# One wide GpSimd operation per step in the last bodies, and ScalarE in place of GpSimd for the small operations of the last normalisation

## The chip, the core and the metric

One core of one Trainium2 chip runs the program. The metric is the device time of one execution in microseconds (us), the median of a few runs; lower is better.

## The reference, cut to what matters

The input is 8 sequences of 512 rows, 128 features each. A four-headed attention stage gives `h`. Then `h` is normalised and goes through three parallel things whose results are added to `h`:

```
new   = tanh(xin[t] + state @ W_res.T);  state = 0.95*new + 0.05*state     # 512 steps, one after the other
ssm   = A_bar[t]*ssm + B_bar[t]                                            # a linear recurrence, 512 steps
gate  = sigmoid(x @ W_gate.T + b_gate)
h     = h + readout(state)*gate + readout(ssm)*(1 - gate)
readout(s) = gelu(layernorm(s) @ W_ro.T + b_ro)
h     = h + ffn(layernorm(h))
```

With the shapes and inputs given here, the last stage comes down to `h + layernorm(h)`: one row's mean and variance, and `out = h*(1 + r) - mean*r` with `r = (var + eps)^-0.5`. That is the "last normalisation" of this text.

## The kernel before, in words

The 512 steps of the tanh recurrence are a chain through all engines, and the kernel is built around it: everything else is placed by hand between the steps. A body is 16 steps; there are 32 bodies. In one step ScalarE takes the pre-activation from PSUM and writes `y16` (L749, half precision), `y` in full precision (L752) and the kept share `kp` (L754). VectorE forms the two **low parts**, `y_lo` (L1222) and `kp_lo` (L1229 in the last bodies); TensorE multiplies `y16`, `kp` and then the low parts into the next pre-activation (L1695 to L1710). The next step's L749 can only start when the matmul of `kp_lo` (L1710) is done. Every engine works through its own instructions strictly in the order written.

In the last seven bodies (25 to 31) the attention is finished and the **readout** of 32 tiles of 128 rows is woven in, one tile per **round** of four steps, in a software pipeline. This text calls the four steps of a round u0 to u3 and the round `n`; round `n` begins `4*n` steps after body 25 does. In round `n` these things happen for different tiles:

- TensorE: `read_one` at u1, u2, u3 for tile n and at u0 for tile n-1; the one at u1 waits until VectorE has scaled tile n-2.
- ScalarE: sums of squares of tile n-1 at u0 and u1 (L879), one-column means (L872), at u2 `gelu` of tile n-2 (L868), at u3 the final `norm` of tile n-4 (L861). Once per body, at u2 of its second round, it also moves the states of the body before (L768).
- GpSimd: at u0 `gated` and `blend` of tile n-3 (L593, L597); at u2 `r_var` and `r_dev` of tile n-1 (L604, L607), then the four small operations of the last normalisation of tile n-3 (L615 variance plus eps, L617 the power, L620 one plus it, L621 minus mean times it); at u3 `difference` and `base` of tile n-2 (L630, L631). `difference`, `base`, `gated` and `blend` are the four wide ones, 128x128.
- VectorE: after the low parts, a recurrence scan at even steps (`recur`, L1503, from body 29 on in two halves, L1497 and L1500) and its input at odd steps (`feed_scaled`, L1486); the scale of tile n-2's second half at u0 and of tile n-1's first half at u3 (L1458), which needs `r_dev`; and at u1 the statistics of tile n-3 (L1531 and L1534), which need `blend`. At some steps there is a scan over the states too (L1334, L1342).

After body 31 there is no recurrence left; eight more rounds (`rest_of_readouts`, `alone=True` in the code) finish the readout. There VectorE does the wide operations itself (L1509 to L1517).

Counting semaphores tie the engines: `h2_ready` counts blends, `ln_stats` statistics, `ln_pow_ready` powers, `ln_dev_ready` finished small operations, `kp_lo_ready` VectorE's second low part.

Of the kernel before, what the change touches and what calls it, by code (L numbers as in the profile page):

```python
# [24 lines left out]
ALU = mybir.AluOpType  # L25
# [5 lines left out]
P = 128  # L31
# [5 lines left out]
STEPS = 16  # L37
# [23 lines left out]
def build(nc, x, w_wall, w_mats, w_rows, out):  # L61
    ctx = ExitStack()
    with ctx:
        def sb(name, shape, dt=F32):
            return ctx.enter_context(nc.sbuf_tensor(name, shape, dt))
# [116 lines left out]
        r_dev = sb("r_dev", [P, 2, 2])  # L182
        ln_st = sb("ln_st", [P, 6])
        ln_mv = sb("ln_mv", [P, 2, 2])
        ln_small = sb("ln_small", [P, 2, 3])
        ssm = keep[:, 0:SSM_LEN].rearrange("p (m q n) -> p m q n", m=NH, q=NQ + 1)
        r_pre = k32[:, 0:4 * P].rearrange("p (e r n) -> p e r n", e=2, r=2)
        r_act = k32[:, 512:512 + 4 * P].rearrange("p (e r n) -> p e r n", e=2, r=2)
# [113 lines left out]
        ln_var_ready = sem("ln_var_ready")  # L302
        ln_pow_ready = sem("ln_pow_ready")
        ln_dev_ready = sem("ln_dev_ready")
        r_out = sem("r_out")
        out_done = sem("out_done")
        halves_moved = sem("halves_moved")
# [166 lines left out]
        def _(pool):  # L474
# [110 lines left out]
                    tiles_at(work, p, i + AHEAD)  # L585

            def readout(u, n, e, active, alone=False):
                def blend_ends(j):
                    now = h_of(j)
                    if j == FULL:  # L590
                        pool.wait_ge(halves_moved, 16 * 8)
                    pool.wait_ge(r_diff_ready, j + 1)
                    g.tensor_tensor(r_diff, r_diff, gate_of(j), ALU.mult  # L593
                                    ).then_inc(r_blend, 1)
                    pool.wait_ge(r_blend, j + 1)
                    pool.wait_ge(r_base_ready, j + 1)
                    g.tensor_tensor(now, r_base, r_diff, ALU.add).then_inc(h2_ready, 1)  # L597

                if 3 in active and u == 0 and n <= IN_SCAN:
                    blend_ends(n - 3)  # L600
                if 1 in active and u == 2:
                    j = n - 1
                    pool.wait_ge(r_squared, 2 * j + 2)
                    g.tensor_tensor(r_var[:, :], r_ss[:, 1 - e, :], r_eps[:, :], ALU.add).then_inc(r_var_ready, 1)  # L604
                    pool.wait_ge(r_var_ready, j + 1)
                    pool.wait_ge(readout_scaled, j - 1 + TWO_FREE)
                    g.tensor_tensor(r_dev[:, 1 - e, :], r_var[:, :], minus_half[:, :].to_broadcast([P, 2]), ALU.pow  # L607
                                    ).then_inc(r_dev_ready, 1)
                if 3 in active and u == 2:
                    j = n - 3  # L610
                    s = 1 - e
                    pool.wait_ge(ln_stats, j + 1 + FREE)
                    if j > 1:
                        pool.wait_ge(r_out, j - 1)
                    g.tensor_tensor(ln_small[:, s, 0:1], ln_mv[:, s, 1:2], eps_col[:, :], ALU.add).then_inc(ln_var_ready, 1)  # L615
                    pool.wait_ge(ln_var_ready, j + 1)
                    g.tensor_tensor(ln_small[:, s, 1:2], ln_small[:, s, 0:1], minus_half[:, :], ALU.pow  # L617
                                    ).then_inc(ln_pow_ready, 1)
                    pool.wait_ge(ln_pow_ready, j + 1)
                    g.tensor_tensor(ln_small[:, s, 0:1], ln_small[:, s, 1:2], ones[:, 0:1], ALU.add)  # L620
                    g.tensor_scalar(ln_small[:, s, 2:3], ln_mv[:, s, 0:1], ln_small[:, s, 1:2], minus_one[:, :], ALU.mult, ALU.mult  # L621
                                    ).then_inc(ln_dev_ready, 1)
                if 2 in active and u == 3 and not alone:
                    j = n - 2
                    now = h_of(j)
                    if j == FULL:
                        pool.wait_ge(halves_moved, 16 * 8)
                    pool.wait_ge(r_gelu, j + 1 + TWO_FREE)
                    pool.wait_ge(h2_ready, j + TWO_FREE)
                    g.tensor_tensor(r_diff, r_act[:, e, 0, :], r_act[:, e, 1, :], ALU.subtract).then_inc(r_diff_ready, 1)  # L630
                    g.tensor_tensor(r_base, r_act[:, e, 1, :], now, ALU.add).then_inc(r_base_ready, 1)  # L631

            pool.wait_ge(h_ready, NT)
            pool.wait_ge(gate_scaled, NT)
# [9 lines left out]
        def _(act):  # L644
# [211 lines left out]
            def readout(u, n, e, active, alone=False):  # L856
                def norm(j, s):
                    act.wait_ge(ln_dev_ready, j + 1 + TWO_FREE)
                    if j == FULL:
                        act.wait_ge(halves_moved, 16 * 8)  # L860
                    a_.activation(gate_of(j),  # L861
                                  h_of(j), ACT.Identity,
                                  scale=ln_small[:, s, 0:1], bias=ln_small[:, s, 2:3]).then_inc(r_out, 1)

                def gelu(j):
                    act.wait_ge(readout_scaled, j + 1 + TWO_FREE)
                    act.wait_ge(h2_ready, j - 1 + TWO_FREE)
                    a_.activation(r_act[:, e, :, :], r_pre[:, e, :, :], ACT.Gelu).then_inc(r_gelu, 1)  # L868

                def mean_of(j, r, e):  # L870
                    act.wait_ge(read_piece, j * 4 + 2 * r + 2 + EIGHT_FREE)
                    a_.activation(r_mean[:, e, r:r + 1], PS[:, read_banks(j, e) + r, 3 * P:3 * P + 1], ACT.Copy).then_inc(r_mean_ready, 1)  # L872

                def spread_of(j, r, e):
                    act.wait_ge(r_mean_ready, 2 * j + r + 1)
                    if j > 1:
                        act.wait_ge(r_var_ready, j - 1)
                    pairs = PS[:, read_banks(j, e) + r, 0:NH * P].rearrange("p (m n) -> p m n", m=NH)
                    a_.activation(r_sq, pairs, ACT.Square, bias=r_mean[:, e, r:r + 1], accum_out=r_ss[:, e, r:r + 1]  # L879
                                  ).then_inc(r_squared, 1)  # L880

                if 1 in active and u == 0:
                    spread_of(n - 1, 0, 1 - e)
                if 1 in active and u == 1:
                    mean_of(n - 1, 1, 1 - e)
                    spread_of(n - 1, 1, 1 - e)
                if 2 in active and u == 2:
                    gelu(n - 2)
                if 0 in active and u == 3:
                    mean_of(n, 0, e)  # L890
                if 4 in active and u == 3:
                    norm(n - 4, e)
# [22 lines left out]
        def _(dve):  # L915
# [603 lines left out]
            def readout(u, n, e, active, alone=False):  # L1519
                if 0 in active and alone and u < NH:  # L1520
                    two_halves(1, NH * (n - SPLIT) + u)
                if 2 in active and u == 0 and alone:
                    if n > IN_SCAN:
                        scale_reads(n - 2, 0, e)
                    scale_reads(n - 2, 1, e).then_inc(readout_scaled, 1)
                if 3 in active and u == (2 if alone else 1):
                    j = n - 3
                    if j == FULL:
                        dve.wait_ge(halves_moved, 16 * 8)
                    dve.wait_ge(h2_ready, j + 1 + TWO_FREE)  # L1530
                    v.bn_stats(ln_st[:, :], h_of(j)).then_inc(ln_stat_a, 1)  # L1531
                    dve.wait_ge(ln_stat_a, j + 1)
                    dve.wait_ge(ln_dev_ready, j - 1 + TWO_FREE)
# [516 lines left out]
```

## Time and profile before

| what | value |
|---|---|
| three runs | 593.39, 593.71, 597.16 us; median 593.71 |
| the profiled execution | 593.23 us, of which the profile's span is 591.4 us |
| busy in the span | TensorE 94%, VectorE 87%, ScalarE 76%, GpSimd 35% |
| bodies 25 to 31 | 448.6 to about 569.2 us of the span |
| rounds 3 to 27 in them | 462.0 to 569.2 us |

A row of a timeline gives the start in us from the span's beginning, the duration in us, the engine, the line, the operation, what it writes and reads, a count, and sometimes how long the engine sat idle before it and what released it. PE is TensorE's matmul, DVE VectorE, ACT ScalarE, POOL GpSimd. Consecutive instructions of one engine overlap a little in their recorded durations.

### The profile page before, as it was taken

Reading aid. Unit: us, or ns where it says so; the run is one execution under the profiler, and the core shown is the slowest. Engines: PE = TensorE matmul, PEld = TensorE weight load, DVE = VectorE, ACT = ScalarE, POOL = GpSimd, SP = SyncE. Lnnn points to the kernel's source line nnn. Section 1 sums busy time; section 2 is a strip of 40 time slices with the busy share of each in tenths; the row PEclk is TensorE's granted clock in tenths of the full one; section 3 lists DMA queues with packets and bytes.
Section 4 is the critical chain, followed back from the end, with each engine's and each line's share of the span. In section 5 each row is a group of like instructions: output and inputs, shape, how many; then the busy total and the mean of one; then the engine's idle time right before and its main releaser. Section 6 shows DMA issues by size and latency. Waiting matters only on the chain.

```text
span 591.4 us, 28970 instructions
## 1 busy us (share of the span) xinstructions
PE 558.3 (94%) x11369; PEld 458.2 (77%) x11369; DVE 513.6 (87%) x2277; ACT 449.1 (76%) x2303; POOL 209.7 (35%) x442
## 2 busy tenths in 40 slices
PE   6899998999999999999999999999999999999972
PEld 2555554888888888888888887888898888998862
DVE  6799998899888888988999999999678888889975
ACT  4678986777788878878877787778678677777764
POOL 2458684111011101111110111011100799898886
PEclk8999999999999999999999999999999999999998
DMA  6000000000000000000000000000000300000001
GB/s 227 2 2 1 2 2 1 4 4 3 4 4 4 4 4 3 3 4 4 4 3 4 4 3 3 4 4 4 4 3 3 78 17 20 17 21 16 20 16 32
DMA packets 8632, 8.34 MB, mean 14 GB/s; under 512 B 944, under 2 KB 7088, under 8 KB 8496
## 3 DMA queue, kind: packets, MB, share of 16 engines
q1 hardware_dynamic: 8208, 5.51, 3.3%
q8 instruction: 89, 1.46, 1.1%
q10 hardware_dynamic: 288, 0.99, 0.6%
q14 instruction: 47, 0.39, 0.2%
HBM read 3.35 MB, written 2.10 MB: 9 GB/s over the span
## 4 chain that ended last, share of the span: by engine, by line
PE 65%; POOL 20%; DVE 7%; issue 4%; ACT 2%; DMA 1%; POOLq 0%; SPq 0%; ACTq 0%; DVEq 0%
PE PS L1695 21%; PE PS L1745 14%; POOL r_dev L607 4%; PE PS L1716 4%; PE PS L1706 3%; POOL ln_small L617 3%; DVE top L1097 3%; PE PS L1654 3%; PE PS L1644 2%; PE PS L1645 2%; PE PS L1582 2%; PE PS L1619 2%; PE PS L1710 2%; PE PS L1702 2%; POOL k L630 2%
## 5 line engine op out<-in xcount | busy, mean ns | idle before, releaser
L749 ACT ACTIVATE y<-PS 128x16 f16<-128x16 f32 x512 | 93.8, 183 | 100.7 <-PE PS L1710 93.0
L1745 PE MATMUL PS<-ballast,ident 128*128 128x440 f16 (+7 forms) x614 | 135.8, 295 | 0.0
L1695 PE MATMUL PS<-y_lo,res_hi 128*128 128x8 f16 x2048 | 127.6, 168 | 3.3 <-DVE y_lo L1222 1.9
L1695 PE MATMUL PS<-y,res_hi 128*128 128x8 f16 x2048 | 127.4, 168 | 0.8 <-ACT y L749 0.7
L1695 PEld LDWEIGHTS PS<-y,res_hi 128*128 128x128 f16 x2048 | 96.3, 96 | 39.3 <-ACT y L749 19.2
L1222 DVE TENSOR_TENSOR y_lo<-y_body,y 128x16 f16<-128x16 f32 x496 | 90.5, 182 | 41.3 <-ACT y_body L752 33.6
L1695 PE MATMUL PS<-y,res_lo 128*128 128x8 f16 x2048 | 123.4, 166 | 0.0
L523 POOL TENSOR_TENSOR small<-small,minus_half 128x2 f32<-128x2 f32 x32 | 25.7, 804 | 252.8 <-DVE y_lo L1222 251.4
L754 ACT ACTIVATE kp<-PS 128x16 f32<-128x16 f32 x512 | 98.5, 192 | 0.0
L1695 PEld LDWEIGHTS PS<-y_lo,res_hi 128*128 128x128 f16 x2048 | 86.3, 96 | 6.6 <-DVE y_lo L1222 4.7
L752 ACT ACTIVATE y_body<-PS 128x16 f32<-128x16 f32 x496 | 88.5, 178 | 0.0
L1097 DVE TENSOR_REDUCE top<-PS 128x1 f32<-128x512 f32 x128 | 86.8, 683 | 1.0 <-PE PS L1619 0.2
L1710 PE MATMUL PS<-kp_lo,carry_id 128*128 128x16 f16 x512 | 87.5, 171 | 0.0
L1695 PEld LDWEIGHTS PS<-y,res_lo 128*128 128x128 f16 x2048 | 87.4, 96 | 0.0
L1702 PE MATMUL PS<-kp,carry_id_top 128*128 128x16 bf16 x512 | 86.5, 169 | 0.0
L681 ACT ACTIVATE prob<-PS 128x512 f32<-128x512 f32 x128 | 79.5, 621 | 3.6 <-PE PS L1631 3.6
L690 ACT ACTIVATE prob_hi<-PS 128x512 f16<-128x512 f32 x128 | 79.3, 619 | 1.8 <-PE PS L1631 1.8
L1135 DVE TENSOR_TENSOR prob_lo<-prob,prob_hi 128x512 f16<-128x512 f32 x98 | 66.9, 684 | 0.0
L1226 DVE TENSOR_TENSOR kp_lo<-kp 128x16 f16<-128x16 f32 x384 | 64.4, 168 | 0.0
L1706 PE MATMUL PS<-ballast,ident 128*128 128x112 f16 x276 | 57.8, 209 | 0.0
L1702 PEld LDWEIGHTS PS<-kp,carry_id_top 128*128 128x128 bf16 x512 | 49.0, 96 | 0.0
L1710 PEld LDWEIGHTS PS<-kp_lo,carry_id 128*128 128x128 f16 x512 | 48.8, 95 | 0.0
(255 smaller groups left out, 1494.4 us busy)
## 6 DMA issues: line engine op xcount, KB each, us to landing
ys<-in_x SPq DMA_DIRECT2D x8, 256.0 KB, 8.3
out<-gate_all SPq DMA_DIRECT2D x24, 64.0 KB, 1.5
mats<-in_mats ACTq DMA_DIRECT2D x1, 709.0 KB, 5.3
last<-h_all SPq DMA_DIRECT2D x4, 128.0 KB, 2.7
last<-gate_all SPq DMA_DIRECT2D x4, 128.0 KB, 2.5
out<-last SPq DMA_DIRECT2D x16, 32.0 KB, 1.9
rows<-in_rows ACTq DMA_DIRECT2D x1, 257.5 KB, 7.5
wall<-in_wall SPq DMA_DIRECT2D x1, 256.0 KB, 5.1
```

Source lines behind the costliest of these rows:

```text
L681: one = a_.activation(prob[:, a, :], X[a], ACT.Exp, scale=e_of[j % B])
L690: a_.activation(prob_hi[:, a, :], X[a], ACT.Exp, scale=e_of[j % B]).then_inc(prob_ready, 1)
L749: a_.activation(y16[:, :].rearrange("p (m b) -> p m b", m=NH), pre, ACT.Tanh, scale=back).then_inc(y16_ready, 1)
L752: a_.activation(newest(t, i).rearrange("p (m b) -> p m b", m=NH), pre, ACT.Tanh, scale=back).then_inc(acted, 1)
L754: a_.activation(kp[:, :].rearrange("p (m b) -> p m b", m=NH), pre, ACT.Copy, scale=keep_scale).then_inc(kp_ready, 1)
L1097: v.reduce_max(top[:, a:a + 1], X[a], AX_X).then_inc(top_ready, 1)
L1222: v.tensor_tensor(y_lo[:, :], newest(t, i), y16[:, :], ALU.subtract).then_inc(lo_ready, 1)
L1695: t_.matmul(dst[:, m, :], wts[:, k, m * P:m * P + P], st[:, k * B:k * B + B], start=False, stop=False, skip_group_check=True)
L1702: t_.matmul(dst, carry_id_top[:, :], kp_hi, start=False, stop=False, skip_group_check=True)
L1706: t_.matmul(PS[:, t % 2, 0:zeros], ident16[:, :], ballast[:, 0:zeros], start=False, stop=False, skip_group_check=True)
L1710: t_.matmul(dst, carry_id[:, :], kp_lo[:, :].rearrange("p (m b) -> p m b", m=NH), start=False, stop=True, skip_group_check=True).then_inc( ...
L1745: t_.matmul(at[:, 0:size], ident16[:, :], ballast[:, 0:size], start=False, stop=True, skip_group_check=True)
```

## The change

GpSimd's four wide operations are spread over the round: `base` at u0, `gated` at u1, `blend` at u2 (all of tile n-3), `difference` of tile n-2 at u3. Each first waits for `kp_lo_ready` of its own step. `r_var` and `r_dev` stay at u2 and now come behind `blend`. Of the last normalisation GpSimd keeps the power alone, now at u1, one round later than before and behind `gated`. ScalarE does the others for tile n-4: the variance at u0, two one-column scalings at u2 ahead of `gelu`, the bias at u3 ahead of `norm`. VectorE's statistics move from u1 to u3, ahead of the scale of tile n-1. In the rounds after the last body the same small operations are ScalarE's, without the wait for low parts. `norm` itself stays in its place.

```diff
 GpSimd
+                def behind_low_parts():
+                    if not alone:
+                        pool.wait_ge(kp_lo_ready, FIRST_READ * STEPS + 4 * n + u + 2)
+                def difference_of(j):
+                    pool.wait_ge(r_gelu, j + 1 + TWO_FREE)
+                    pool.wait_ge(h2_ready, j + TWO_FREE)
+                    behind_low_parts()
+                    g.tensor_tensor(r_diff, r_act[:, e, 0, :], r_act[:, e, 1, :], ALU.subtract).then_inc(r_diff_ready, 1)
+                def base_of(j):
...
+                    behind_low_parts()
+                    g.tensor_tensor(r_base, r_act[:, 1 - e, 1, :], h_of(j), ALU.add).then_inc(r_base_ready, 1)
+                def gated_of(j):
                     pool.wait_ge(r_diff_ready, j + 1)
+                    behind_low_parts()
                     g.tensor_tensor(r_diff, r_diff, gate_of(j), ALU.mult).then_inc(r_blend, 1)
+                def blend_of(j):
                     pool.wait_ge(r_blend, j + 1)
                     pool.wait_ge(r_base_ready, j + 1)
+                    behind_low_parts()
+                    g.tensor_tensor(h_of(j), r_base, r_diff, ALU.add).then_inc(h2_ready, 1)
+                def norm_power(j):
+                    s = j % 2
+                    pool.wait_ge(ln_var_ready, j + 1)
+                    if j > 1:
+                        pool.wait_ge(ln_signed, j - 1)
+                    g.tensor_tensor(ln_small[:, s, 1:2], ln_small[:, s, 3:4], minus_half[:, :], ALU.pow).then_inc(ln_pow_ready, 1)
                 if 3 in active and u == 0 and n <= IN_SCAN:
-                    blend_ends(n - 3)
+                    base_of(n - 3)
+                if 3 in active and u == (0 if alone else 1) and n <= IN_SCAN:
+                    gated_of(n - 3)
+                if 3 in active and u == (0 if alone else 2) and n <= IN_SCAN:
+                    blend_of(n - 3)
+                if 4 in active and u == 1 and n <= IN_SCAN:
+                    norm_power(n - 4)
                 if 1 in active and u == 2:
...
-                if 3 in active and u == 2:
...                 (the four small operations of tile n-3)
+                if 3 in active and u == 2 and alone:
+                    norm_power(n - 3)
                 if 2 in active and u == 3 and not alone:
...                 (difference and base of tile n-2)
+                    difference_of(n - 2)
 ScalarE
+                def norm_var(j, s):
+                    act.wait_ge(ln_stats, j + 1 + FREE)
...
+                    a_.activation(ln_small[:, s, 3:4], ln_mv[:, s, 1:2], ACT.Identity, bias=eps_col[:, :]).then_inc(ln_var_ready, 1)
+                def norm_scales(j, s):
+                    act.wait_ge(ln_pow_ready, j + 1)
+                    a_.activation(ln_small[:, s, 0:1], ln_small[:, s, 1:2], ACT.Identity, bias=ones[:, 0:1])
+                    a_.activation(ln_small[:, s, 4:5], ln_small[:, s, 1:2], ACT.Copy, scale=-1.0).then_inc(ln_signed, 1)
+                def norm_bias(j, s):
+                    act.wait_ge(ln_signed, j + 1)
+                    a_.activation(ln_small[:, s, 2:3], ln_mv[:, s, 0:1], ACT.Copy, scale=ln_small[:, s, 4:5]).then_inc(ln_dev_ready, 1)
+                if 4 in active and u == 0 and n <= IN_SCAN:
+                    norm_var(n - 4, e)
+                if 4 in active and u == 2:
+                    norm_scales(n - 4, e)
                 if 2 in active and u == 2:
                     gelu(n - 2)
+                if 3 in active and u == 2 and alone:
+                    norm_var(n - 3, 1 - e)
+                if 4 in active and u == 3:
+                    norm_bias(n - 4, e)
 VectorE
-                if 3 in active and u == (2 if alone else 1):
+                if 3 in active and u == (2 if alone else 3):
...                 (statistics of tile n-3)
```

## Rows read from the trace of the kernel before

**Rows 1.** Chain of waits over rounds 3 to 27, its line of shares.
```profile
by line: POOL r_dev L607 16.6%; POOL ln_small L617 12.8%; issue 11.7%; POOL k L593 9.5%; POOL k L630 9.3%; POOL k L631 8.9%; POOL h_all L597 8.7%; POOL ln_small L621 7.3%; POOL ln_small L615 4.7%; POOL ln_small L620 4.6%; POOL r_var L604 4.
```

**Rows 2.** Busy time by stretch, rounds 3 to 27; clock, DMA share and GB/s come last.
```profile
461.99:569.22 107.23, 102.04 (x1815) 94.05 (x1814) 93.48 (x426) 80.89 (x506) 94.61 (x246) 1.00 0.09 23
```

**Rows 3.** Groups by line in that stretch: count, busy us, mean ns, idle before, releaser.
```profile
L1222 DVE TENSOR_TENSOR y_lo<-y_body,y 128x16 f16<-128x16 f32 x84 | 18.2, 217 | 5.7 <-ACT y_body L752 3.5
...
L607 POOL TENSOR_TENSOR r_dev<-r_var,minus_half 128x2 f32<-128x2 f32 x25 | 17.8, 713 | 2.0 <-POOL r_var L604 0.2
...
L1503 DVE TENSOR_TENSOR_SCAN keep<-keep,PS 128x128 f32<-128x128 f32 x31 | 14.5, 467 | 0.0
...
L617 POOL TENSOR_TENSOR ln_small<-ln_small,minus_half 128x1 f32<-128x1 f32 x25 | 13.8, 551 | 2.0
...
L621 POOL TENSOR_SCALAR ln_small<-ln_mv,ln_small,minus_one 128x1 f32<-128x1 f32 x24 | 8.4, 349 | 0.0
...
L1531 DVE BATCH_NORM_STATS2 ln_st<-h_all 128x6 f32<-128x128 f32 x24 | 7.0, 290 | 3.7 <-POOL h_all L597 2.9
...
L1500 DVE TENSOR_TENSOR_SCAN keep<-keep,PS 128x64 f32<-128x64 f32 x16 | 5.6, 347 | 0.6
...
L615 POOL TENSOR_TENSOR ln_small<-ln_mv,eps_col 128x1 f32<-128x1 f32 x25 | 5.4, 216 | 0.0
...
L1534 DVE BATCH_NORM_AGGREGATE ln_mv<-ln_st 128x2 f32<-128x6 f32 x25 | 4.6, 182 | 1.0
```

**Rows 4.** Timeline of one step u3 that nothing held up, and the next L749.
```profile
495.35 0.18 ACT L749 ACTIVATE y<-PS 128x16 f16<-128x16 f32 x1 [0.36 <-PE PS L1710]
...
495.64 0.18 DVE L1222 TENSOR_TENSOR y_lo<-y_body,y 128x16 f16<-128x16 f32 x1 [0.27 <-ACT y_body L752]
...
495.73 0.23 DVE L1229 SCALAR_TENSOR_TENSOR kp_lo<-PS,setup,kp 128x16 f16<-128x16 f32 x1
...
495.87 0.28 DVE L1486 SCALAR_TENSOR_TENSOR PS<-keep,PS 128x128 f32<-128x128 f32 x1
...
496.07 0.34 DVE L1458 SCALAR_TENSOR_TENSOR k<-PS,r_dev,ro_row 128x128 f32<-128x128 f32 x1
...
496.24 0.18 ACT L749 ACTIVATE y<-PS 128x16 f16<-128x16 f32 x1
```

**Rows 5.** Timeline, two places where VectorE and GpSimd start together.
```profile
492.41 0.50 DVE L1222 TENSOR_TENSOR y_lo<-y_body,y 128x16 f16<-128x16 f32 x1
492.42 0.46 POOL L630 TENSOR_TENSOR k<-k 128x128 f32<-128x128 f32 x1
...
569.12 0.42 DVE L1342 TENSOR_TENSOR_SCAN ys<-keep_halves,ys 128x128 f32<-128x128 f32 x1
569.13 0.39 POOL L620 TENSOR_TENSOR ln_small<-ln_small,ones 128x1 f32<-128x1 f32 x1
```

**Rows 6.** Timeline, a wide GpSimd operation and the independent small one behind it.
```profile
498.17 0.46 POOL L597 TENSOR_TENSOR h_all<-k 128x128 f32<-128x128 f32 x1
...
498.58 0.19 POOL L604 TENSOR_TENSOR r_var<-r_ss,r_eps 128x2 f32<-128x2 f32 x1
```

**Rows 7.** Timeline of ScalarE: a late gelu and the step behind it; a mean and a norm.
```profile
490.76 0.42 ACT L868 ACTIVATE k<-k 128x256 f32<-128x256 f32 x1
...
491.07 0.19 ACT L749 ACTIVATE y<-PS 128x16 f16<-128x16 f32 x1
...
571.27 0.17 ACT L872 ACTIVATE r_mean<-PS 128x1 f32<-128x1 f32 x1 [0.76 <-PE PS L1954]
...
571.34 0.49 ACT L861 ACTIVATE last<-last,ln_small 128x128 f32<-128x128 f32 x1
```

**Rows 8.** Timeline after the last body: end of a sum, the gelu, GpSimd's answer.
```profile
577.00 0.19 ACT L879 ACTIVATION_READ_ACCUMULATOR k<-PS,r_mean 128x1 f32 x1
577.09 0.40 ACT L868 ACTIVATE k<-k 128x256 f32<-128x256 f32 x1
...
577.27 0.19 POOL L604 TENSOR_TENSOR r_var<-r_ss,r_eps 128x2 f32<-128x2 f32 x1 [0.40 <-ACT k L879]
```

More of the change, by code:

```diff
@@ L184, in build @@
         ln_mv = sb("ln_mv", [P, 2, 2])
-        ln_small = sb("ln_small", [P, 2, 3])
+        ln_small = sb("ln_small", [P, 2, 5])
         ssm = keep[:, 0:SSM_LEN].rearrange("p (m q n) -> p m q n", m=NH, q=NQ + 1)
@@ L304, in build @@
         ln_dev_ready = sem("ln_dev_ready")
+        ln_signed = sem("ln_signed")
         r_out = sem("r_out")
@@ L587, in readout @@
             def readout(u, n, e, active, alone=False):
-                def blend_ends(j):
-                    now = h_of(j)
+                def behind_low_parts():
[6 more added lines that the diff above has]
+                    g.tensor_tensor(r_diff, r_act[:, e, 0, :], r_act[:, e, 1, :], ALU.subtract).then_inc(r_diff_ready, 1)
@@ L595, in blend_ends @@
                     pool.wait_ge(r_blend, j + 1)
                     pool.wait_ge(r_base_ready, j + 1)
-                    g.tensor_tensor(now, r_base, r_diff, ALU.add).then_inc(h2_ready, 1)
-                if 3 in active and u == 0 and n <= IN_SCAN:
-                    blend_ends(n - 3)
+                    behind_low_parts()
[5 more added lines that the diff above has]
+                        pool.wait_ge(ln_signed, j - 1)
+                    g.tensor_tensor(ln_small[:, s, 1:2], ln_small[:, s, 3:4], minus_half[:, :], ALU.pow
+                                    ).then_inc(ln_pow_ready, 1)
@@ L603, in readout @@
                     pool.wait_ge(r_squared, 2 * j + 2)
+                    pool.wait_ge(r_dev_ready, j + FREE)
                     g.tensor_tensor(r_var[:, :], r_ss[:, 1 - e, :], r_eps[:, :], ALU.add).then_inc(r_var_ready, 1)
@@ L608, in readout @@
                                     ).then_inc(r_dev_ready, 1)
-                if 3 in active and u == 2:
[L610 to L622, printed above, removed]
-                if 2 in active and u == 3 and not alone:
[L624 to L631, printed above, removed]
+                if 3 in active and u == 2 and alone:
+                    norm_power(n - 3)
+                if 2 in active and u == 3 and not alone:
+                    difference_of(n - 2)
             pool.wait_ge(h_ready, NT)
@@ L886, in readout @@
                     spread_of(n - 1, 1, 1 - e)
+                def norm_var(j, s):
+                    act.wait_ge(ln_stats, j + 1 + FREE)
+                    if j > 1:
+                        act.wait_ge(ln_pow_ready, j - 1)
+                    a_.activation(ln_small[:, s, 3:4], ln_mv[:, s, 1:2], ACT.Identity, bias=eps_col[:, :]).then_inc(ln_var_ready, 1)
[10 more added lines that the diff above has]
+                    norm_scales(n - 4, e)
                 if 2 in active and u == 2:
                     gelu(n - 2)
+                if 3 in active and u == 2 and alone:
+                    norm_var(n - 3, 1 - e)
+                if 4 in active and u == 3:
+                    norm_bias(n - 4, e)
                 if 0 in active and u == 3:
@@ L1530, in readout @@
                     dve.wait_ge(h2_ready, j + 1 + TWO_FREE)
+                    dve.wait_ge(ln_stats, j + FREE)
                     v.bn_stats(ln_st[:, :], h_of(j)).then_inc(ln_stat_a, 1)
```

## The prediction

> **What bounds the kernel now.** The change touches only the rounds of bodies 25 to 31 and the eight rounds after them, so I read the chain of waits over rounds 3 to 27 first. It runs almost entirely over GpSimd: the two powers, the four wide operations, the small ones [rows 1]. The busy times say the same: GpSimd works 94.6 of 107.2 us there, 88%, and VectorE 93.5 [rows 2]. There are 25 rounds (25 powers, [rows 3]), so one takes 107.23 / 25 = 4.29 us now.
>
> A full engine on the chain does not yet say what its relief is worth; for that I look at what one step needs. In the step that nothing held up, `y_lo` begins 0.29 us after L749, `kp_lo` ends at 0.61, and the next L749 comes at 0.89, which is 0.60 after `y_lo` began [rows 4]. So a late `y_lo` lengthens its step, where the readout matmuls leave no slack. Two things that GpSimd does make it late. A wide operation that starts together with it stretches it from 0.18 to 0.50 [rows 4, 5]; and the statistics at u1 idle until `blend` is there, with the next low parts queued behind them. Over the stretch the first comes to 84 x (0.217 - 0.18) = 3.1 us, the second to 3.7 us [rows 3]. These **6.8 us** are all that the rows show as lost to the place of GpSimd's work.
>
> The Trainium skill ("SBUF — State Buffer", Who interferes with whom) has the rule for the first: a VectorE instruction with two SBUF inputs and a GpSimd instruction that reads SBUF exclude each other, and whichever starts first holds the port to its end. The trace agrees: 0.50 against 0.18. The rule also cuts against this change, since the scans over the states have two SBUF inputs as well, and a `blend` behind the low parts of u2 meets them; the trace has that direction too, a one-column operation that takes 0.39 beside such a scan [rows 5].
>
> **What the change costs and brings, round by round.** GpSimd loses L615, L620 and L621, some 0.2 + 0.2 + 0.35 = 0.75 us a round, L620 taken like L615 [rows 3]. By itself this is worth nothing: it counts through the two losses above and through `r_dev`. The four wide operations begin 0.61 + 0.08 = 0.69 us into their steps, where 0.08 is the hop from another engine to GpSimd (577.19 to 577.27, [rows 8]), and end at 1.15, which is 0.26 into the next step at 0.89 and before its `y_lo` at 0.29. So the port stall goes, and with it the wait at u1. What is late next are two queues.
>
> *ScalarE at u2.* The scalings wait for the power, which now stands behind `gated` and so behind the low parts of u1; `gelu` stands behind the scalings, and the L749 of u3 behind `gelu`. From the L749 of u1: low parts 0.61, hop 0.08, the power starts 0.41 after `gated` [rows 6], lasts 0.55 [rows 3], hop back 0.08, which makes 1.73. Two scalings: between 0.07 each (start of the one-column mean to start of the norm behind it) and 0.49 each (the norm's whole duration) [rows 7]. I take 0.07 for the second and 0.19, a mean's whole duration, for the first, which reads two columns: 0.26, near the mean's row because they are one column wide. After `gelu` starts, the next L749 comes 0.31 later [rows 7]. So u1 + u2 = 1.73 + 0.26 + 0.31 = **2.30 us**.
>
> On the scalings the Trainium skill ("ScalarE: Activation LUTs", What ACT_TABLE_LOAD costs) speaks against the change: 280 ns plus the elements with a column as bias, 186 ns without, neighbours overlapping by 93 ns. That would be 0.28 for the two, where the mean's row alone would give 0.14: by the page the sum is 0.5 us higher than mine, by the mean's row 3 us lower.
>
> *VectorE at u3.* `feed_scaled` is at 0.52 to 0.80 [rows 4]; the statistics follow with an overlap of 0.08 (as L1458 follows L1486, [rows 4]) at 0.72 to 1.01, their second half to 1.19 [rows 3], the scale of tile n-1 at 1.11 to 1.45, and `y_lo` of u0 at 1.37 instead of 0.89 + 0.29 = 1.18. Its next L749 is 0.60 behind: u3 + u0 = **1.97 us**. Is `r_dev` in time for that scale? At u2 `blend` starts at 0.69, `r_var` at 1.10, `r_dev` some 0.27 later for 0.71: it ends at 2.08 of u2. With u1 at 0.9 to 1.0, u2 is 1.3 to 1.4, so that is 0.7 to 0.8 of u3; it is needed by 1.03. Slack: about 0.25.
>
> A round is then 2.30 + 1.97 = 4.27 against 4.29: 25 x (-0.02) = -0.5 us. To this come the rounds whose scan at u0 is split: two halves of 0.35 instead of 0.47 [rows 3] push `y_lo` of u1, the head of the first queue, by 0.23; 16 second halves, two a round, are 8 rounds, +1.8. Scans over the states that hold up `blend` or lengthen VectorE's queue at u3: 0.2 us in five or so, +1. (If the slack covers them all, nothing; if it covers none, 0.3 in half of the rounds, +4.) `norm_var` at u0 lies beside VectorE's long step, `norm_bias` at u3 before a `norm` that is not late: nothing, or 0.1 a round if u0 becomes short.
>
> *After the last body.* `gelu` follows directly on ScalarE's sum [rows 8], so two scalings ahead of it cost 0.26 in about three rounds whose next work hangs on it; in the first such round `gelu` waits for a power behind three wide operations, +0.3; the very last small operations get shorter by about 0.2. Together +0.9. No DMA moves and SyncE's waits stay.
>
> **Sum:** -0.5 + 1.8 + 1.0 + 0.9 = +3.2 us on the profiled execution's 593.23, so 596.4; the median of the runs, 593.71, is 0.48 above that execution, so **596.9 us**.
>
> **Rivals.**
> *Faster.* The two queues cost less than I add up, because the scalings take 0.07 each and VectorE's pile at u3 falls into time it already has. Then the 6.8 us come back: 586.9. For it: GpSimd holds the whole chain of waits [rows 1]. Against: the chain low part, `gated`, power, scalings, `gelu` has no place to hide, since each link is in order on its engine; even with 0.07 it is 2.18 us for two steps.
>
> *Slower: GpSimd is late with `r_dev`.* At u2 `blend` now stands ahead of `r_var` and `r_dev`, and at u3 `difference` stands behind them. If `r_dev` ends later than 1.03 of u3, VectorE's scale waits with the low parts of u0 behind it, and these then meet `difference` on the port, as in [rows 5]. Price: an `y_lo` longer by 0.32 in most rounds, less the slack used, about 0.25 x 25 = 6 us: 603. It decides once GpSimd is more than 0.25 us behind; a scan over the states that holds the port for 0.42 does that. The Trainium skill's rule on the shared port, above, is this rival's own, and by it such a scan blocks `blend` whenever it is first.
>
> *The waits on the low parts do nothing,* because GpSimd always comes to its wide operations later than `kp_lo`; then they run back to back as now and stretch `y_lo` as now, and only the small operations have moved: 594, no change. Against it: the power leaves GpSimd free well before the next low part.
>
> **How the numbers follow.** My forecast 0.53, faster 0.15, GpSimd late 0.22, waits without effect 0.10. The unknowns of the forecast span -3 (scalings at the mean's price) -2.8 (no additions) to +4 and more: 591 to 602. The range goes from **589 to 604**: below it most of the faster rival, above it the upper part of the slow one and scalings near the norm's price. A difference of about 1% is what a measurement of this kernel tells from none, 587.8 to 599.6. Faster by more: 0.14 (the faster rival). Slower by more: 0.30 (the slow rival and the upper end of the forecast). Within: 0.56.
>
> **What the profile after would show.** `y_lo` back at 0.18 in u0 and its group mean near that; the statistics without idle before them. `gelu` idle until the power, and step u2 at 1.3 to 1.4 us; step u0 about 1.1 with `y_lo` late behind L1458. GpSimd's busy time down by 0.75 x 25 = 19 us in the stretch. The forecast is wrong if u2 stays near 1.0 (the power is earlier than I have it), or if L1458 at u3 starts only after `r_dev` (the slow rival).

## The result, and the profile after

The changed kernel takes **601.23 us** (median; 598.88 to 602.99), the kernel before beside it 593.69. The ratio is 1.0123, 95% interval 1.0091 to 1.0154: slower by a little over 1%, though the interval reaches just below 1%. The forecast was 596.9 with the range 589 to 604, so the sign and the range held, and the size was 4.3 us short. A time within 1% of before, which the forecast gave the largest chance, did not come.

From the page of the changed kernel: span, busy time of each engine, TensorE's granted clock in 40 slices. The last line is the chain of waits over rounds 3 to 27, the view of [rows 1].

```profile
span 599.7 us, 29119 instructions
PE 563.1 (94%) x11369; PEld 462.8 (77%) x11369; DVE 507.5 (85%) x2277; ACT 471.7 (79%) x2431; POOL 188.7 (31%) x346
PEclk8999999999999999999999999999999999997797
by line: issue 12.3%; PE PS L1733 7.5%; DVE k L1495 7.1%; PE PS L1990 6.9%; DVE kp_lo L1266 5.8%; POOL ln_small L622 5.5%; POOL k L608 4.8%; ACT k L882 4.3%; PE PS L1965 4.2%; DVE PS L1523 3.3%; PE PS L1989 3.1%; DVE y_lo L1259 3.0%; DVE ke
```

The chain of the rounds ran through GpSimd before [rows 1]; now no line of GpSimd has more than 5.5% of it. Yet the span is 8.3 us longer. Where these lie, the table by stretch tells (us, then busy time and instructions of PE, PEld, DVE, ACT, POOL, then the granted clock, DMA share, GB/s):

```profile
461.42:575.56 114.14, 105.85 (x1815) 97.51 (x1814) 87.61 (x424) 96.81 (x601) 80.10 (x174) 0.94 0.09 22
461.42:548.20 86.78, 79.50 (x1431) 73.99 (x1431) 69.40 (x332) 75.06 (x468) 62.05 (x135) 1.00 0.10 25
548.20:561.80 13.60, 13.60 (x169) 12.63 (x169) 9.46 (x47) 9.71 (x60) 8.61 (x19) 0.50 0.04 11
575.56:599.70 24.14, 9.30 (x56) 7.38 (x56) 14.65 (x59) 17.73 (x76) 11.57 (x23) 0.78 0.10 25
```

The first row is rounds 3 to 27. They took 107.23 us before [rows 2], so +6.91 here. The last row is what follows the last body: 591.4 - 569.22 = 22.18 us before, 24.14 now, +1.96. Round 3 starts 0.57 us earlier; 0.30 of that stands already at the start of round 0, ahead of the change. That makes +8.3. The third row shows something that the prediction did not have: TensorE at the lower clock for 13.6 us.

Groups by line in rounds 3 to 27 (count, busy us, mean ns, idle before, releaser):

```profile
L1259 DVE TENSOR_TENSOR y_lo<-y_body,y 128x16 f16<-128x16 f32 x84 | 14.5, 173 | 18.0 <-ACT y_body L766 17.6
L1569 DVE BATCH_NORM_STATS2 ln_st<-h_all 128x6 f32<-128x128 f32 x24 | 6.8, 285 | 0.0
L622 POOL TENSOR_TENSOR ln_small<-ln_small,minus_half 128x1 f32<-128x1 f32 x24 | 13.5, 561 | 0.0
L608 POOL TENSOR_TENSOR k<-k,gate_all 128x128 f32<-128x128 f32 x24 | 11.0, 457 | 15.4 <-DVE kp_lo L1266 15.4
L603 POOL TENSOR_TENSOR k<-k,h_all 128x128 f32<-128x128 f32 x24 | 10.9, 454 | 12.2 <-DVE kp_lo L1266 12.2
L909 ACT ACTIVATE ln_small<-ln_small,ones 128x1 f32<-128x1 f32 x24 | 7.1, 295 | 7.2 <-POOL ln_small L622 7.2
L910 ACT ACTIVATE ln_small<-ln_small 128x1 f32<-128x1 f32 x24 | 4.5, 188 | 0.0
```

Both losses that the change aims at are gone: `y_lo` is back from 217 to 173 ns, and the statistics idle 0.0 us in place of 3.7 [rows 3]. The idle time has moved instead: GpSimd now waits 27.6 us for `kp_lo` ahead of `gated` and `base`, and ScalarE 7.2 us for the power, ahead of the two scalings. The second of these is on the path. GpSimd's busy time fell by 14.5 us (94.6 to 80.1), not by the forecast 19. Timeline from the L763 of u1 in round 10 (L763 is what was L749) to the L763 of u1 in round 11:

```profile
492.96 0.18 ACT L763 ACTIVATE y<-PS 128x16 f16<-128x16 f32 x1
...
493.35 0.23 DVE L1266 SCALAR_TENSOR_TENSOR kp_lo<-PS,setup,kp 128x16 f16<-128x16 f32 x1
...
493.72 0.46 POOL L608 TENSOR_TENSOR k<-k,gate_all 128x128 f32<-128x128 f32 x1 [0.50 <-DVE kp_lo L1266]
...
493.99 0.18 ACT L763 ACTIVATE y<-PS 128x16 f16<-128x16 f32 x1
...
494.14 0.56 POOL L622 TENSOR_TENSOR ln_small<-ln_small,minus_half 128x1 f32<-128x1 f32 x1
...
494.73 0.29 ACT L909 ACTIVATE ln_small<-ln_small,ones 128x1 f32<-128x1 f32 x1 [0.41 <-POOL ln_small L622]
...
494.93 0.19 ACT L910 ACTIVATE ln_small<-ln_small 128x1 f32<-128x1 f32 x1
495.02 0.40 ACT L882 ACTIVATE k<-k 128x256 f32<-128x256 f32 x1
...
495.33 0.16 ACT L763 ACTIVATE y<-PS 128x16 f16<-128x16 f32 x1
...
495.46 0.70 POOL L640 TENSOR_TENSOR r_dev<-r_var,minus_half 128x2 f32<-128x2 f32 x1
...
496.26 0.16 ACT L763 ACTIVATE y<-PS 128x16 f16<-128x16 f32 x1
...
496.45 0.33 DVE L1495 SCALAR_TENSOR_TENSOR k<-PS,r_dev,ro_row 128x128 f32<-128x128 f32 x1
496.70 0.17 DVE L1259 TENSOR_TENSOR y_lo<-y_body,y 128x16 f16<-128x16 f32 x1
...
497.28 0.18 ACT L763 ACTIVATE y<-PS 128x16 f16<-128x16 f32 x1
```

Step u2 lasts 495.33 - 493.99 = 1.34 us, since `gelu` starts only at 495.02. Follow it back: two scalings, the power, `gated`, and the low parts of u1. Steps u1 and u2 make 2.37 us, u3 and u0 1.95.

### The profile page after: what moved, and what is told of

The parts are those of the page before. It is cut to its first block, busy times and chain, and to the rows that moved or that the text cites. A ratio compares the mean times of both kernels' runs of the same rounds, so it can differ in the third digit from the quotient of the medians.

```text
span 599.7 us, 29119 instructions
## 1 busy us (share of the span) xinstructions
PE 563.1 (94%) x11369; PEld 462.8 (77%) x11369; DVE 507.5 (85%) x2277; ACT 471.7 (79%) x2431; POOL 188.7 (31%) x346
## 4 chain that ended last, share of the span: by engine, by line
PE 71%; DVE 13%; ACT 6%; issue 4%; POOL 3%; DMA 1%; DVEq 0%; POOLq 0%; SPq 0%; ACTq 0%
PE PS L1733 22%; PE PS L1783 14%; PE PS L1754 4%; PE PS L1744 3%; DVE top L1134 3%; PE PS L1692 2%; PE PS L1682 2%; PE PS L1748 2%; PE PS L1683 2%; PE PS L1740 2%; PE PS L1620 2%; PE PS L1657 2%; PE PS L1990 2%; PE PS L1669 2%; DVE k L1495 2%
## 5 line engine op out<-in xcount | busy, mean ns | idle before, releaser
L763 ACT ACTIVATE y<-PS 128x16 f16<-128x16 f32 x512 | 93.5, 183 | 83.6 <-PE PS L1748 76.0
L1259 DVE TENSOR_TENSOR y_lo<-y_body,y 128x16 f16<-128x16 f32 x496 | 86.5, 174 | 53.6 <-ACT y_body L766 47.7
L768 ACT ACTIVATE kp<-PS 128x16 f32<-128x16 f32 x512 | 97.1, 190 | 0.0
```

Of the source, the lines that this page charges most:

```text
L763: a_.activation(y16[:, :].rearrange("p (m b) -> p m b", m=NH), pre, ACT.Tanh, scale=back).then_inc(y16_ready, 1)
L768: a_.activation(kp[:, :].rearrange("p (m b) -> p m b", m=NH), pre, ACT.Copy, scale=keep_scale).then_inc(kp_ready, 1)
L1259: v.tensor_tensor(y_lo[:, :], newest(t, i), y16[:, :], ALU.subtract).then_inc(lo_ready, 1)
```

## The experiments

The starts of L749 or its counterpart bound the steps; the last step, which has no successor, counts as 0.90 us. The table gives the mean step over rounds 3 to 27 of the profiled execution, the stretch, its granted clock, the time after the last body, and the ratio to the kernel before.

| kernel | u0 | u1 | u2 | u3 | stretch us | clock | tail us | ratio (95%) |
|---|---|---|---|---|---|---|---|---|
| before | 1.10 | 1.12 | 1.08 | 0.99 | 107.2 | 1.00 | 22.2 | 1 |
| changed | 1.13 | 1.07 | 1.38 | 0.98 | 114.1 | 0.94 | 24.1 | 1.0123 (1.0091 to 1.0154) |
| e1 gelu first | 1.14 | 1.07 | 1.13 | 1.00 | 108.2 | 1.00 | 22.4 | 1.0040 (1.0011 to 1.0070) |
| e2 power first | 1.21 | 1.07 | 1.12 | 1.05 | 111.0 | 0.94 | 23.7 | 1.0045 (1.0022 to 1.0068) |
| e3 no low wait | 1.21 | 1.11 | 1.12 | 1.11 | 113.6 | 0.94 | 22.5 | none |
| e4 ballast | 1.10 | 1.06 | 1.39 | 0.96 | 112.4 | 0.98 | 24.4 | 1.0115 (1.0086 to 1.0144) |
| e5 small alone | 1.04 | 1.02 | 1.06 | 1.08 | 105.0 | 1.00 | 21.1 | 0.9932 (0.9910 to 0.9955) |
| e6 spread alone | 1.63 | 1.09 | 1.24 | 1.16 | 128.1 | 0.79 | 24.5 | 1.0401 (1.0327 to 1.0475) |
| e7 scans at u1 | 1.09 | 1.06 | 1.16 | 0.94 | 106.1 | 1.00 | 22.4 | 0.9960 (0.9940 to 0.9981) |
| e8 | 1.18 | 1.06 | 1.00 | 0.92 | 104.1 | 1.00 | 23.1 | 0.9934 (0.9909 to 0.9959) |
| e9 | 1.06 | 1.02 | 1.00 | 1.15 | 105.8 | 1.00 | 21.6 | 0.9956 (0.9942 to 0.9970) |
| e10 | 1.04 | 1.02 | 1.00 | 1.16 | 105.3 | 1.00 | 21.6 | 0.9962 (0.9949 to 0.9976) |

The expectations speak of a theory Q throughout: what counts is where a small operation stands in an engine's queue, ahead of `gelu` on ScalarE or ahead of the scale on VectorE.

**e1, gelu ahead of the scalings** (ScalarE, u2):

```diff
-                if 4 in active and u == 2:
-                    norm_scales(n - 4, e)
                 if 2 in active and u == 2:
                     gelu(n - 2)
+                if 4 in active and u == 2:
+                    norm_scales(n - 4, e)
```

> The changed kernel, but ScalarE takes gelu at u2 ahead of the two one-column scalings instead of behind them (in the rounds after the last body too). Theory Q (the queue on ScalarE, gelu waiting for GpSimd's power, is what makes u2 1.34 us long): u2 falls to about 1.03 in the rounds from 4 on, which is 0.3 x 24 = 7 us; TensorE idles less and keeps its clock, 2.7 us; against it r_dev now ends some 0.1 us too late for VectorE's scale at u3, so u0 grows from 1.03 to about 1.15, 3 us back. About 594. Rival G (GpSimd late with r_dev, waiting behind blend, is the cost): the order on ScalarE changes nothing, 601.

594.98 us against 592.95 before: theory Q. Two lines of order are worth 6.3 us of span (593.4 against 599.7): 5.9 in the rounds, most of it in u2, and 1.7 in the tail, less a start that is 1.3 later. The stretch kept the full clock, so this pair of executions also counts what the lower clock cost the changed kernel; by the ratios (1.0123 and 1.0040) the order is worth some 5 us. Two things remain in the stretch. Where ScalarE also moves states (round 9, 13, and so on), u2 still takes 1.32 us, because there `gelu` follows the copy and a scaling follows `gelu`. And the shorter u2 has used up `r_dev`'s slack. Timeline at the end of round 10's u3:

```profile
496.56 0.70 POOL L640 TENSOR_TENSOR r_dev<-r_var,minus_half 128x2 f32<-128x2 f32 x1
...
497.05 0.16 ACT L763 ACTIVATE y<-PS 128x16 f16<-128x16 f32 x1
...
497.30 0.35 DVE L1495 SCALAR_TENSOR_TENSOR k<-PS,r_dev,ro_row 128x128 f32<-128x128 f32 x1
497.57 0.17 DVE L1259 TENSOR_TENSOR y_lo<-y_body,y 128x16 f16<-128x16 f32 x1
```

`r_dev` ends at 497.26 and the scale follows at 497.30, 0.25 into u0; `y_lo` comes at 0.52. At the same place of the changed kernel these are 0.19 and 0.44, and u0 takes 1.03 us against 1.11 here.

**e2, the power ahead of `gated`** (GpSimd, u1):

```diff
+                if 4 in active and u == 1 and n <= IN_SCAN:
+                    norm_power(n - 4)
                 if 3 in active and u == (0 if alone else 1) and n <= IN_SCAN:
                     gated_of(n - 3)
...
-                if 4 in active and u == 1 and n <= IN_SCAN:
-                    norm_power(n - 4)
```

> The changed kernel, but GpSimd takes the power of tile n-4 at u1 ahead of gated instead of behind it, so it does not stand behind the low parts. Theory Q: the power ends in u1, the scalings and gelu wait for nothing, u2 falls to about 1.0, like the run with gelu first but without its gain after the last body: about 594. Rival G: no change, or a little slower because gated starts up to 0.05 us later: 601.

596.42 us, nearer to Q's 594 than to 601. The plain u2 falls to 0.99 us although the scalings still stand ahead of `gelu`: it was the wait for the late power that counted in the rounds, and ScalarE's own 0.29 us for the two scalings fits into the step. The profiled execution lost some of it again at the lower clock (0.94 over the stretch).

**e3, no waits for the low parts:**

```diff
                 def behind_low_parts():
-                    if not alone:
-                        pool.wait_ge(kp_lo_ready, FIRST_READ * STEPS + 4 * n + u + 2)
+                    pass
```

> The changed kernel without the waits of the four wide operations on the low parts of their step. Theory Q: gated and the power come up to 0.5 us earlier, u2 falls towards 1.0 to 1.1; but the wide operations meet y_lo on the shared port again, 0.2 to 0.3 us in one or two steps of a round, so about half is given back: about 597. Rival W (the waits have no effect, GpSimd comes later than the low parts anyway): 601, and the same trace.

Inconclusive as a time: 598.41 to 616.15 us in four runs, with mean clocks from 0.989 down to 0.937, and no ratio. What the trace shows is that the waits do something. Without them u2 falls to 1.12 us, nearly as far as theory Q has it, u0 and u3 grow to 1.21 and 1.11, and `y_lo` is stretched as before:

```profile
L1258 DVE TENSOR_TENSOR y_lo<-y_body,y 128x16 f16<-128x16 f32 x84 | 18.4, 220 | 15.7 <-ACT y_body L765 15.5
```

220 ns against 173 with them and 217 before [rows 3].

**e4, a ballast matmul of 512 columns at the end of u2** (TensorE, rounds 0 to 23), to see what the lower clock costs:

```diff
+                    if not alone and n < FULL:
+                        keep_clock(PS[:, read_banks(n, e) + 1, :])
```

> The changed kernel with one more ballast matmul of 512 columns on TensorE at the end of u2 in rounds 0 to 23, in the gap while ScalarE waits for the power. Theory C (part of the loss is TensorE's clock, which fell to its lower level in rounds 22 to 24 after the gaps at u2): the granted clock stays at its upper level there, 2.7 us, so 598.5. Rival: the clock falls for another reason or the ballast is in the way: 601 or more.

600.42 us, ratio 1.0115 against 1.0123: no difference that can be told. The trace tells more. The ballast costs nothing in a plain round (4.31 to 4.33 us, 4.32 without it), and rounds 22 to 24, now at the full clock, take 4.53, 4.53 and 4.54 us, 13.60 together against 16.30 in the changed kernel: these are theory C's 2.7 us. But the profiled execution had the lower clock for some 3 us elsewhere, in rounds 20 and 21, where round 20 took 5.24 us against 4.59, and round 3 starts 1.1 us later, so its span is only 0.4 us shorter. The clock is not most of the loss: the 1.34 us of u2 stay, and the ratio is 1.0115.

**e5, the small operations alone.** The kernel before; ScalarE takes the small operations, with `gelu` first; the wide operations and statistics stay:

```diff
 GpSimd (blend_ends at u0 and difference, base at u3 as before)
+                if 4 in active and u == 1 and n <= IN_SCAN:
+                    norm_power(n - 4)
                 if 1 in active and u == 2:
...
+                    pool.wait_ge(r_dev_ready, j + FREE)
-                if 3 in active and u == 2:
...                 (the four small operations)
 ScalarE
...                 (norm_var at u0)
                 if 2 in active and u == 2:
                     gelu(n - 2)
+                if 4 in active and u == 2:
+                    norm_scales(n - 4, e)
...                 (norm_bias at u3)
```

> The kernel before with one part of the change alone: the four wide operations stay where they were, GpSimd keeps of the last normalisation only norm_power, and ScalarE does norm_var, the two scalings and norm's bias, with gelu ahead of the scalings; GpSimd also waits for r_dev's consumer event ahead of r_var. Theory Q (what counts is the queue order in which a small operation stands ahead of a step's gelu or of VectorE's feed; GpSimd itself has slack): GpSimd is relieved of some .75 us a round, the difference then starts right after r_dev and meets y_lo of u3 (about +.2 us there) while u0 is freed by as much: about 592, no change within 1%. Rival F (GpSimd's fullness is the bound of the kernel before): 5 to 6 us faster than before, about 587.

590.44 us against 593.37, **faster** by 0.7% by the ratio, between the two theories. Two groups and a place in the timeline say what came and what did not:

```profile
L1245 DVE TENSOR_TENSOR y_lo<-y_body,y 128x16 f16<-128x16 f32 x84 | 17.8, 211 | 7.1 <-ACT y_body L752 4.3
...
L1554 DVE BATCH_NORM_STATS2 ln_st<-h_all 128x6 f32<-128x128 f32 x24 | 6.8, 285 | 0.0
```

```profile
508.63 0.46 POOL L598 TENSOR_TENSOR h_all<-k 128x128 f32<-128x128 f32 x1
508.67 0.45 DVE L1245 TENSOR_TENSOR y_lo<-y_body,y 128x16 f16<-128x16 f32 x1
```

Of the 6.8 us counted as lost, the statistics' 3.7 of idle time are gone, because GpSimd reaches `blend` earlier. The port stall stays: 84 x (0.211 - 0.18) = 2.6 us against 3.1. The stretch is 2.2 us shorter, so not all of the 3.7 came back, and the tail 1.0. Rival F had the sign, Q the reason that it was not more: `difference` now meets `y_lo` of u3, and u3 grew from 0.99 to 1.08 us.

**e6, the spreading alone.** The changed kernel, but GpSimd does the four small operations itself, at u1 behind `gated`:

```diff
-                    norm_power(n - 4)
+                    norm_small(n - 4)
...
-                if 4 in active and u == 2:
-                    norm_scales(n - 4, e)
...                 (norm_var and norm_bias go too)
```

> The other part alone: the four wide operations one to a step, each behind the low parts, but GpSimd does all four small operations of the last normalisation (behind gated at u1, at u2 for the last tile), ScalarE none. Gelu at u2 waits for nothing and u2 falls back to about 1.0 us. Theory Q: r_dev then ends some .75 us later than in the changed kernel, its slack of about .25 us is gone, VectorE's scale at u3 waits and takes y_lo of u0 with it: +.5 to .7 us a round against the changed kernel's u3 plus u0, against .33 saved in u2: 605 to 610. Rival H (spreading is harmless, and only the scalings ahead of gelu cost anything): the time before, about 593.

616.59 us: theory Q's place, and more than its price. Timeline in round 5 to 6:

```profile
475.18 0.18 ACT L769 ACTIVATE y<-PS 128x16 f16<-128x16 f32 x1
...
475.31 0.70 POOL L646 TENSOR_TENSOR r_dev<-r_var,minus_half 128x2 f32<-128x2 f32 x1
...
476.05 0.35 DVE L1478 SCALAR_TENSOR_TENSOR k<-PS,r_dev,ro_row 128x128 f32<-128x128 f32 x1 [0.43 <-POOL r_dev L646]
476.32 0.17 DVE L1242 TENSOR_TENSOR y_lo<-y_body,y 128x16 f16<-128x16 f32 x1
...
476.90 0.18 ACT L769 ACTIVATE y<-PS 128x16 f16<-128x16 f32 x1 [0.94 <-PE PS L1731]
```

VectorE idles 0.43 us for `r_dev`, `y_lo` of u0 comes 1.14 us after that step's L769 at 475.18, and u0 takes 1.72. Over the stretch VectorE idles before this scale for `r_dev` 16 times, 5.4 us; in the changed kernel it never does. This is the slow rival of the prediction, as it looks when it is at work. Part of the rest of the 616 is the clock: it was 0.79 over the stretch, and at the lower level a plain round took 5.47 to 5.50 us (rounds 8, 20, 21) against 4.82 to 4.94 (rounds 6, 14, 18).

**e7, VectorE's scans over the states one step earlier**, on top of e1:

```diff
-                late = (2, 6, 10)
+                late = (1, 5, 9)
...
-                if i in (BODIES - 4, BODIES - 3) and t in (7, 14):
+                if i in (BODIES - 4, BODIES - 3) and t in (9, 13):
...
-                if i == BODIES - 2 and t % 4 == 2:
+                if i == BODIES - 2 and t % 4 == 1:
```

> e1_gelu_first plus VectorE's scans over the states moved one step earlier, from u2 to u1, so that the rounds with such a scan (one in four) don't hold gelu of u2 behind it. In e1 u2 took 1.32 us in those rounds against 1.04 in the others, .28 times 7 rounds: theory M gains 1.8 us against e1, about 593. Rival N (the scan costs u1 what it cost u2): no change against e1, about 595.

591.64 us: the size was right (2.1 us in the stretch), the place wrong. The 1.32 us rounds stayed, since ScalarE's copy makes them and not the scan. What went were single long steps: u3 of round 8 from 1.61 to 0.93, u0 of round 14 from 1.48 to 1.16, u3 of round 19 from 1.49 to 0.92. In e1 the scan at u2 of round 8 met `blend`:

```profile
486.77 0.46 POOL L615 TENSOR_TENSOR h_all<-k 128x128 f32<-128x128 f32 x1
486.82 0.96 DVE L1371 TENSOR_TENSOR_SCAN ys<-keep_rows,ys 128x256 f32<-128x256 f32 x1 [0.22 <-issue]
```

At u1 the same scan starts first, at 484.24, and takes 0.68; the `gated` behind it takes 0.70 instead of 0.46. That has a price of its own: the power comes later, and with it the scalings, which stand ahead of the next step's L763 on ScalarE. So u2 of rounds 4, 6 and 8 rose from 1.04 to 1.28 us, and the gain is what the shorter u3 and u0 leave over.

**e8, e9, e10: on the way to a better version.** e8 is the changed kernel with the power ahead of `gated`, the scans at u1, and the scalings and the bias on VectorE at u2 behind its recurrence:

```diff
 VectorE
+                if 4 in active and u == 2:
+                    j = n - 4
+                    dve.wait_ge(ln_pow_ready, j + 1)
...
+                    v.tensor_scalar(ln_small[:, e, 0:1], ln_small[:, e, 1:2], 1.0, None, ALU.add)
+                    v.tensor_scalar(ln_small[:, e, 2:3], ln_mv[:, e, 0:1], ln_small[:, e, 1:2], -1.0, ALU.mult, ALU.mult
+                                    ).then_inc(ln_dev_ready, 1)
```

> The changed kernel with norm_power ahead of gated at u1, the two scalings and the bias of the last normalisation on VectorE at u2 behind its recurrence, so that ScalarE does norm_var and norm alone, and the scans over the states at u1 as in e7. Theory Q: nothing stands ahead of gelu at u2; u2 falls to about 1.0 in all rounds, 1.7 us for the rounds with a scan and .9 for the others against e1: about 590.5. Rival V (VectorE is full: two more operations push y_lo of u3 by their .13 us or so, in each of 25 rounds): 595.

590.62 us, as Q has it. It has the shortest stretch of all, and the shortest u2 and u3 together (1.00, 0.92); u0 has 1.18, because `r_dev` behind `blend` is late there (in round 9 it ends at 486.24, 0.30 into u0, and the scale follows at 486.27).

e9 is e5 with the same VectorE lines in place of ScalarE's scalings and bias.

> e5_small_alone with the two scalings and the bias of the last normalisation on VectorE at u2 behind its recurrence, as in e8_best, in place of ScalarE's. In e5 the rounds in which ScalarE copies a part to the side (MOVE, one round in four) still have 1.32 us in u2, since gelu and a scaling stand behind the copy; in e8 they have 1.05. Theory Q: 6 rounds by .27, 1.6 us less than e5, about 589. Rival V (the two operations, .13 and .21 long, end at 1.17 of u2 and push y_lo of u3, which started at 1.29 in e5, in the rounds with more on VectorE): as e5 or slower, 590.5 to 592.

590.68 us, no gain on e5: rival V, by the number and in the main by its reason. u2 gave what Q expected (1.06 to 1.00, 1.6 us), and u3 took it back (1.08 to 1.15, 1.9 us). In rounds 5, 6, 8, 9 and 21, which make 1.4 of the 1.9 us, the two new VectorE operations stand ahead of `y_lo` of u3, which starts 0.60 to 0.67 us into the step against 0.29 to 0.51 in e5. Round 6:

```profile
477.29 0.18 ACT L749 ACTIVATE y<-PS 128x16 f16<-128x16 f32 x1 [0.35 <-PE PS L1728]
...
477.80 0.13 DVE L1541 TENSOR_SCALAR ln_small<-ln_small 128x1 f32<-128x1 f32 x1
...
477.84 0.21 DVE L1542 TENSOR_SCALAR ln_small<-ln_mv,ln_small 128x1 f32<-128x1 f32 x1
477.96 0.32 DVE L1232 TENSOR_TENSOR y_lo<-y_body,y 128x16 f16<-128x16 f32 x1
```

In rounds 13 and 17 `y_lo` starts on time, but the earlier start of u3 has brought it under `difference`, 0.14 us in each. Round 13:

```profile
506.90 0.46 POOL L630 TENSOR_TENSOR k<-k 128x128 f32<-128x128 f32 x1
507.01 0.39 DVE L1232 TENSOR_TENSOR y_lo<-y_body,y 128x16 f16<-128x16 f32 x1 [0.18 <-ACT y_body L752]
```

e10 is e9 with the half scan of two bodies at u2 instead of u3 (`t in (10, 14)` instead of `(7, 14)`).

> e9_small_vector with VectorE's half scan over the states of two of the last bodies moved from u3 to u2 (second step of the round's second half). In e5 the round behind a half scan at u3 had 1.35 us in u0 (the scale of half 1 waits behind the feed) against .95 in others. Theory M: two such rounds by .4, less .1 to .2 each for u2: about .5 us less than e9. Rival N: u2 is as full as u3, no change against e9.

591.07 us, no change in the runs; u0 of rounds 14 and 18 fell from 1.48 to 1.22 as expected, and the stretch of the profiled execution is 0.5 us shorter. e5 and e8 have the lowest ratios, and e5 and e7 to e10 all beat the kernel before; which of e5 and e8 is better the intervals don't tell.

## Why the prediction was right or wrong

**What bounds the kernel: right, but idle time is not yet time won.** Both losses that the prediction read as 6.8 us are gone from the changed kernel's groups. e5 removed the larger one, 3.7 us of idle time, by itself, and its stretch became 2.2 us shorter.

**The queue on ScalarE: right, mis-sized by 0.07 us a round.** u1 + u2 is 2.37 us, forecast 2.30. In round 10, counted from the L763 of u1: low parts to 0.62 (forecast 0.61), hop to `gated` 0.14 (0.08), `gated` to the power 0.42 (0.41), power to scaling 0.59 (0.55 and 0.08), scalings to `gelu` 0.29 (0.26), `gelu` to the next L763 0.31 (0.31). The hop was taken from a tail place with one waiter [rows 8], and from `kp_lo` it is longer. On the scalings the Trainium skill ("ScalarE: Activation LUTs", What ACT_TABLE_LOAD costs) was the better guide than the mean's row: 295 and 188 ns measured against its 280 and 186. 25 rounds of 0.07 are about 1.7 us.

**The pile on VectorE at u3: right.** u3 + u0 is 1.95 us in round 10 to 11, forecast 1.97; `r_dev` ended at 0.83 of u3, forecast 0.7 to 0.8, and was in time.

**The split scan: right in size.** In rounds 19 to 21 u1 + u2 is 2.58 us, 0.21 above the plain round; forecast 0.23.

**The scans over the states: mis-sized.** Forecast +1 us; against the plain 4.32 us of after, rounds 8, 12, 14 and 18 took 0.38, 0.34, 0.44 and 0.32 more, and u3 of round 19 another 0.25, together 1.7. Round 3, 0.33 shorter, gave some of it back.

**The clock: missing from the sum.** The rounds up to 548.2 us ran at the granted clock 1.00, the next 13.6 us at 0.50, which is 1.2 in place of 2.4 GHz. Rounds 22 to 24 took 16.30 us there, against 3 x 4.53 for a round like 21, which e4 shows for these very rounds at the full clock: 2.7 us, the largest part that the forecast lacked. It isn't in every execution alike: the four runs of the changed kernel have spans of 597.1, 599.1, 599.7 and 601.2 us at mean clocks of 0.990, 0.984, 0.977 and 0.974. Even the first is 5.7 us above the span before, where the forecast had 3.2.

**After the last body: forecast +0.9, measured +1.96.** The order that the prediction priced is there: the sum of squares ends, and the two scalings come ahead of `gelu`:

```profile
580.82 0.19 ACT L893 ACTIVATION_READ_ACCUMULATOR k<-PS,r_mean 128x1 f32 x1
...
580.91 0.28 ACT L909 ACTIVATE ln_small<-ln_small,ones 128x1 f32<-128x1 f32 x1
...
581.10 0.19 ACT L910 ACTIVATE ln_small<-ln_small 128x1 f32<-128x1 f32 x1
...
581.19 0.40 ACT L882 ACTIVATE k<-k 128x256 f32<-128x256 f32 x1
```

That is 0.28 us, and it stands so in four rounds (at 580.9, 584.6, 587.4 and 590.3 us); in a fifth, at 578.3, the scalings wait for the power first. Three were counted, but the count does not explain the miss. Counted from the end of the last body, the first `gelu` comes 1.67 us later than with `gelu` first (e1), but the second, at 581.19, only 0.32 later. The third follows after 3.72 us, with a spell at the lower clock on the way (0.51 from 582.3 to 585.7), against 2.60 in e1, which was at the full clock there; the distances behind it are 2.77, 2.84 and 2.02 against 2.75, 2.60 and 2.01. So 1.1 of the 1.7 us by which e1's tail is shorter arise in that one distance. The granted clock over the tail was 0.78, against 0.88 before; how the 1.96 us divide between the clock and the scalings stays open.

The sum was 596.4 for the profiled execution and that came to 601.5. The 5.1 us are, by these steps, about 2.7 from the clock, 1.7 from u1 and u2, 0.4 from the scans over the states, 1.1 from the tail, which holds a second spell of the lower clock, less 0.6 from the earlier start of round 3 and 0.2 that the estimates do not close. So a good half of this execution's miss is the clock, which the sum did not have; of the four runs the one with the highest mean clock, 0.990, took 598.88 us.

**The rivals.** The waits do have effect (e3). The slow rival's mechanism was not at work in the changed kernel, where VectorE never idled for `r_dev`. It was one short step away: e1 used its slack up, and in e6 it cost some 0.6 us in a plain u0 (1.72 against 1.10). The fast rival did not come, since the queue on ScalarE that it priced low was there. On the shared port the Trainium skill ("SBUF — State Buffer", Who interferes with whom) says that the one who starts first blocks the other. The trace agrees both ways: a scan of 0.68 took 0.96 behind `blend`, and `gated` 0.70 instead of 0.46 behind the scan.

**What each part was worth.** By the spans, the small operations on ScalarE with `gelu` first gave 591.4 to 588.7, -2.7 us (e5). The spreading on top cost 4.7 (e1, 593.4): it took away the port stall (u3 -0.08 a round) and paid with u0 +0.10, u1 +0.05 and u2 +0.06. The scalings ahead of `gelu` cost 6.3 (the changed kernel), the lower clock included. By the ratios the three are -0.7%, +1.1% and +0.8%, so which of the two costs is the larger stays open. The change joined one useful part with two costly ones; the prediction summed the whole and did not ask which of its parts could stand alone.

## What to carry to other kernels

Where a chain of steps waits for whatever is late on any engine, relief of a full engine is worth only what was late because of it; read that from the idle and stretched operations, and then look at each moved operation for what now stands behind it in its new queue. A small operation that waits for another engine goes behind the one the next step waits for: here two lines of order were some 5 us by the ratios, and the useful part alone won 3 to 4 us. When a step gets shorter, ask which of the next step's operations now stands behind another in its queue, or meets a neighbour that it used to miss (e9 shows both).

## What the runs showed of the hardware that was not expected

The granted clock fell in the middle of dense work. Two rows of 4 us of the changed kernel's rounds, the columns as above:

```profile
533.00:537.00 4.00, 3.27 (x60) 2.90 (x59) 3.35 (x15) 3.10 (x19) 2.91 (x7) 1.00 0.07 18
...
544.20:548.20 4.00, 3.49 (x70) 3.21 (x68) 3.74 (x19) 3.85 (x22) 2.64 (x7) 1.00 0.07 20
```

TensorE was idle for 0.51 of the 4 us just before the clock fell, but for 0.73 of the 4 us from 533, and after those it stayed at 1.00. In the profiled executions the kernel before and those with the shortest rounds (e1, e5, e7 to e10) kept 1.00 through the whole stretch, and the one with the longest (e6) had 0.79. It differs between executions of one kernel too: another one of e1 had a mean clock of 0.976 and a span of 599.0 us, where the profiled one had 0.996 and 593.4. So a change that lengthens the steps may be charged twice, which these runs suggest and do not show. What sets off a single fall they do not settle.
